# Mixture stage: one-hot lists shared differently between the engines, bias products interleaved, two result planes summed by TensorE

**Profiler page.** How to read it: one execution, slowest core, us unless ns; L and a number is a source line. 1 busy time by engine, 2 the same in 40 slices (tenths; PEclk the granted TensorE clock), 3 DMA queues, 4 the chain that set the end, 5 groups by cost and what they waited for, 6 DMA issues and landing times. The chain is left out here.

```text
span 1694.9 us, 30334 instructions
## 1 busy us (share of the span) xinstructions
PE 1444.8 (85%) x9462; PEld 1154.7 (68%) x9462; DVE 1131.4 (67%) x2796; ACT 986.4 (58%) x2395; POOL 731.6 (43%) x634
## 2 busy tenths in 40 slices
PE   6999999999998479999968899996946677999980
PEld 5888888888887245555537766674736656999970
DVE  6886666656656667777735543436669885888877
ACT  6876666666666257777763343432458785555551
POOL 4776666665664121111000156642225304666653
PEclk9999999999999579999986899997887857999995
DMA  4210000000000343223114368861000054999967
GB/s 143 69 56 21 1 1 1 1 1 1 1 1 1 92 129 78 72 72 82 36 37 134 108 169 233 229 163 70 3 1 1 1 209 127 276 280 281 280 203 246
DMA packets 83330, 165.61 MB, mean 98 GB/s; under 512 B 11969, under 2 KB 54737, under 8 KB 80881
## 3 DMA queue, kind: packets, MB, share of 16 engines
q1 hardware_dynamic: 67680, 131.87, 25.8%
q0 software_dynamic: 15072, 31.76, 7.1%
q10 hardware_dynamic: 432, 0.20, 0.0%
HBM read 129.75 MB, written 33.51 MB: 96 GB/s over the span
## 5 line engine op out<-in xcount | busy, mean ns | idle before, releaser
L308 POOL TENSOR_TENSOR all_ctx<-all_ctx,A_sin 128x512 f32<-128x512 f32 x127 | 169.8, 1337 | 190.6 <-ACT all_ctx L338 190.6
L911 DVE TENSOR_REDUCE B_negmax<-bank 128x2 f32<-128x512 f32 x256 | 165.0, 688 | 51.4 <-PE bank L833 48.8
L760 ACT ACTIVATE B_pr<-bank 128x512 f32<-128x512 f32 x256 | 147.9, 602 | 71.0 <-PE bank L824 68.8
L337 ACT COPY all_ctx<-bank 64x512 f32<-64x512 f32 x127 | 74.1, 583 | 155.6 <-DVE A_qT L542 153.1
L2423 PE MATMUL bank<-F_t,F_w 128*128 128x128 f32 x1264 | 155.9, 278 | 0.4 <-ACT F_t L2318 0.4
L2423 PEld LDWEIGHTS bank<-F_t,F_w 128*128 128x128 f32 x1264 | 149.2, 194 | 0.8 <-issue 0.8
L833 PE MATMUL bank<-B_KS,B_QS 128*128 128x256 bf16 x512 | 103.5, 287 | 18.5 <-DMA B_QS<-spread 14.5
L530 DVE RECIPROCAL A_inverse<-A_total 128x4 f32<-128x4 f32 x64 | 11.3, 176 | 153.4 <-ACT all_ctx L381 153.4
L824 PE MATMUL bank<-B_QS,B_KS 128*128 128x256 bf16 x512 | 99.7, 279 | 12.3 <-DMA B_QS<-B_shift 7.8
L2255 POOL DMA_INDIRECT all_ctx<-rows,F_index x79 | 76.9, 974 | 72.1 <-DVE F_index L2537 48.3
L185 PE MATMUL bank<-A_xT_hi,A_wqk_hi 128*128 128x512 f32 x256 | 106.6, 416 | 0.0
(11 more groups left out here) (435 smaller groups left out, 4318.4 us busy)
## 6 DMA issues: line engine op xcount, KB each, us to landing
F_w<-in_m_wb SPq DMA_DIRECT2D x79, 514.0 KB
C_lines<-in_f_wb SPq DMA_DIRECT2D x18, 608.0 KB, 5.4
BC_up<-in_f_wb SPq DMA_DIRECT2D x14, 608.0 KB, 4.5
spread<-B_part SPq DMA_DIRECT2D x16, 384.0 KB, 2.8
c_acc<-C_zero SPq DMA_DIRECT2D x2, 2304.0 KB
BC_down<-in_f_wb SPq DMA_DIRECT2D x7, 608.0 KB, 5.5
all_ctx<-in_wqk SPq DMA_DIRECT2D x16, 256.0 KB, 2.8
F_w_all<-in_m_w SPq DMA_DIRECT2D x1, 4096.0 KB, 12.9
```

Of the source, the lines that this page charges most:

```text
L308: nc.gpsimd.tensor_tensor(to, to, sin[:, None, :].to_broadcast([P, BG, P]), ALU.mult).then_inc(turned[i], 1)
L760: nc.scalar.activation(pr[h % (2 * HB)][:], s_ps[h % 2][:], ACT.Exp).then_inc(p_ready, 1)
L911: nc.vector.tensor_reduce(negmax[:, :, g], m_ps[g % 2][:], AX.X, ALU.max, negate=True).then_inc(max_ready, 1)
```

**Timings so far.**

| | before |
|---|---|
| median of 3 runs | 1695.79 us (1695.47 to 1697.4) |
| profiled execution | 1696.71 us, its span 1694.9 us |
| mean granted TensorE clock | 0.913 |
| PE busy | 1444.8 us (85%) |
| DVE busy | 1131.4 us (67%) |
| ACT busy | 986.4 us (58%) |
| POOL busy | 731.6 us (43%) |

**Reference program.**

```python
    x = _layernorm(x + _L1_xattn_ref(16, 128, 256, L1_xattn_w, L1_xattn_u, x, ctx_2048), axis=-1)
    x = _layernorm(x + _L1_ffn_ref(x, L1_ffn_norm_w, L1_ffn_gate_w, L1_ffn_gate_b, L1_ffn_w1, L1_ffn_b1, L1_ffn_w2, L1_ffn_b2), axis=-1)
...
        t = xf * jax.lax.rsqrt(jnp.mean(xf * xf, axis=-1, keepdims=True) + EPS) * norm_w
        logits = t @ gate_w.T + gate_b
        vals, idx = jax.lax.top_k(logits, TOP_K)
        gates_k = jax.nn.softmax(vals, axis=-1)
        G = jnp.zeros((M, E), x.dtype).at[jnp.arange(M)[:, None], idx].set(gates_k)
        h = jnp.einsum('mh,eoh->emo', t, w1) + b1[:, None, :]
        a = jnp.minimum(h[..., ::2], LIMIT)
        b = jnp.clip(h[..., 1::2], -LIMIT, LIMIT)
        act = a * jax.nn.sigmoid(ALPHA * a) * (b + 1.0)
        y = jnp.einsum('emi,edi->emd', act, w2) + b2[:, None, :]
        delta = jnp.einsum('me,emd->md', G, y)
        return x + delta.reshape(B, S, H)
```

**Change tried.** All `lines` come to lie in one tile. Of the 16 groups of four, ScalarE makes groups 2, 5, 8, 11, 14 and 15 (24 pairs of instructions in place of 32), and VectorE the ten others (40 in place of 32), group by group in the order in which TensorE multiplies them. ScalarE norms eight of its sixteen rows of X ahead of its lists and eight behind them. TensorE makes three pairs of bias products first, and four more between the list products, behind groups 6, 8, 10 and 12. The table `mine` (which expert owns each tile) is made behind the targets instead of ahead of the list's read. In the tail the sum of planes 2 and 3 is taken from GpSimd: TensorE multiplies each by the identity, 512 columns at a time, into the same bank, and VectorE adds the bank to X, piece by piece.

```diff
@@ -2138,7 +2138,7 @@
     at_k = tT[:, 2:4].rearrange("p n c q t -> p (n c q t)")[:, 0:TOP * B * E].rearrange("p (k b e) -> p k b e", k=TOP, b=B)
-    lines = [room.sb(f"line{j}", [P, TOP * B // 2, P], F32R) for j in range(2)]
+    lines = room.sb("lines", [P, TOP * B, P], F32R)
     apart = [tT[:, 0].rearrange("p c q t -> p (c q) t"), tT[:, 1].rearrange("p c q t -> p (c q) t")]
@@ -2149,7 +2149,7 @@
     back = [w2_room[:, 0:B * D], w2_room[:, B * D:2 * B * D], tT[:].rearrange("p n c q t -> p (n c q t)"),
-            lines[0][:].rearrange("p q t -> p (q t)").bitcast(F32)]
+            lines[:, 0:TOP * B // 2].rearrange("p q t -> p (q t)").bitcast(F32)]
     spare_room = room.early["ctx"]
@@ -2165,6 +2165,7 @@
     x_ps = [room.ps([P, 512]) for j in range(2)]
+    sum_ps = up_ps + y_ps + x_ps
     n_ps = y_ps[0][:, B * E:B * E + E]
@@ -2185,8 +2186,8 @@
         "col_ready line_ready line_act_ready list_made spare_ready index_ready")
-    square_ready, x_summed, pool_summed, dve_normed, act_normed = room.sems(
-        "square_ready x_summed pool_summed dve_normed act_normed")
+    square_ready, x_summed, planes_summed, dve_normed, act_normed = room.sems(
+        "square_ready x_summed planes_summed dve_normed act_normed")
     g_turned, g_copied, b2_made, b2_added = room.sems("g_turned g_copied b2_made b2_added")
@@ -2211,8 +2212,12 @@
 
-    def bk(k, b):
-        return k * B + b
+    QUADS = TOP * B // 4
+    BY_SCALAR = (2, 5, 8, 11, 14, 15)
+    BY_VECTOR = [n for n in range(QUADS) if n not in BY_SCALAR]
+    FIRST_ROWS = B // 2
+    FIRST_B2 = 3
+    B2_AFTER = (6, 8, 10, 12)
 
@@ -2278,10 +2283,6 @@
                     scatter(i - 1)
-            for n in range(len(ENDS)):
-                pool.wait_ge(x_back[n], 16 * TOP)
-                nc.gpsimd.tensor_tensor(back[2][:, columns(n)], back[2][:, columns(n)], back[3][:, columns(n)],
-                                        ALU.add).then_inc(pool_summed, 1)
 
@@ -2293,23 +2294,27 @@
                 nc.scalar.copy(gT[:, n], g_ps[n % 2][0:E]).then_inc(g_copied, 1)
-            for b in range(B):
-                row = X[:, b * D:(b + 1) * D]
-                nc.scalar.activation(row, row, ACT.Identity, scale=rstd[:, b:b + 1],
-                                     bias=offset[:, b:b + 1]).then_inc(x_normed, 1)
+            def norm_rows(some):
+                for b in some:
+                    row = X[:, b * D:(b + 1) * D]
+                    nc.scalar.activation(row, row, ACT.Identity, scale=rstd[:, b:b + 1],
+                                         bias=offset[:, b:b + 1]).then_inc(x_normed, 1)
+
+            norm_rows(range(FIRST_ROWS))
             act.wait_ge(low_ready, 1)
-            for n in range(TOP * B // 8):
+            for n, quad in enumerate(BY_SCALAR):
                 reached(act, line_act_ready, n - 1)
-                at = TOP * B // 2 + 4 * n
                 for q in range(4):
-                    m = nc.scalar.activation(apart[n % 2][:, q], iota, ACT.Square, scale=-1.0, bias=low[:, at + q:at + q + 1])
+                    at = 4 * quad + q
+                    m = nc.scalar.activation(apart[n % 2][:, q], iota, ACT.Square, scale=-1.0, bias=low[:, at:at + 1])
                 m.then_inc(square_ready, 1)
...
                 for q in range(4):
-                    b = (at + q) % B
-                    m = nc.scalar.activation(lines[1][:, 4 * n + q], apart[n % 2][:, q], ACT.Relu,
-                                             scale=minus_ids[:, b:b + 1], bias=ids[:, b:b + 1])
+                    at = 4 * quad + q
+                    m = nc.scalar.activation(lines[:, at], apart[n % 2][:, q], ACT.Relu,
+                                             scale=minus_ids[:, at % B:at % B + 1], bias=ids[:, at % B:at % B + 1])
                 m.then_inc(line_act_ready, 1)
+            norm_rows(range(FIRST_ROWS, B))
 
@@ -2377,21 +2382,23 @@
 
-            for n in range(PAIRS - 1):
-                if n == 4:
-                    pe.wait_ge(slot_ready, 1)
-                    pe.wait_ge(g_copied, 4)
+            for n in range(FIRST_B2):
                 add_b2(n)
-            for k in range(TOP):
-                for b in range(0, B, 4):
-                    pe.wait_ge(col_ready, bk(k, b) // 4 + 1)
-                    if k < 2:
-                        pe.wait_ge(line_ready, bk(k, b) // 4 + 1)
-                    else:
-                        pe.wait_ge(line_act_ready, bk(k - 2, b) // 4 + 1)
-                    for at in range(bk(k, b), bk(k, b) + 4):
-                        m = nc.tensor.matmul(list_ps[:, k], lines[k // 2][:, at - k // 2 * 2 * B], col[:, at], start=(at == 0), stop=(at == TOP * B - 1))
-            m.then_inc(list_made, 1)
+            for quad in range(QUADS):
+                pe.wait_ge(col_ready, quad + 1)
+                if quad in BY_SCALAR:
+                    pe.wait_ge(line_act_ready, BY_SCALAR.index(quad) + 1)
+                else:
+                    pe.wait_ge(line_ready, BY_VECTOR.index(quad) + 1)
+                for at in range(4 * quad, 4 * quad + 4):
+                    m = nc.tensor.matmul(list_ps[:, at // B], lines[:, at], col[:, at], start=(at == 0), stop=(at == TOP * B - 1))
+                if quad == QUADS - 1:
+                    m.then_inc(list_made, 1)
+                if quad in B2_AFTER:
+                    if quad == B2_AFTER[0]:
+                        pe.wait_ge(slot_ready, 1)
+                        pe.wait_ge(g_copied, 4)
+                    add_b2(FIRST_B2 + B2_AFTER.index(quad))
 
@@ -2434,6 +2441,13 @@
                     m.then_inc(down_done, 1)
+            for n, (lo, hi) in enumerate(ENDS):
+                pe.wait_ge(x_back[n], 16 * TOP)
+                for piece in range(lo // 2, hi // 2):
+                    for k in (2, 3):
+                        m = nc.tensor.matmul(sum_ps[piece], ident[:], back[k][:, piece * 2 * D:(piece + 1) * 2 * D],
+                                             start=(k == 2), stop=(k == 3))
+                    m.then_inc(planes_summed, 1)
 
@@ -2515,20 +2529,16 @@
                 dve.wait_ge(low_ready, 1)
-                for k in range(TOP):
-                    for b in range(0, B, 4):
-                        at = bk(k, b)
-                        nc.vector.tensor_tensor(col[:, at:at + 4], iota[:, None, 0:COLS].to_broadcast([P, 4, COLS]),
-                                                high[:, at:at + 4, None].to_broadcast([P, 4, COLS]),
-                                                ALU.is_equal).then_inc(col_ready, 1)
-                        if k < 2:
-                            for n in range(b, b + 4):
-                                at = bk(k, n)
-                                m = nc.vector.tensor_scalar(lines[0][:, at], iota, low[:, at:at + 1], ids[:, n:n + 1],
-                                                            ALU.is_equal, ALU.mult)
-                            m.then_inc(line_ready, 1)
-                nc.vector.tensor_tensor(mine[:], owner[:, :, None].to_broadcast([P, TILES, E]),
-                                        iota[:, None, 0:E].to_broadcast([P, TILES, E]), ALU.is_equal).then_inc(mine_ready, 1)
+                for quad in range(QUADS):
+                    at = 4 * quad
+                    nc.vector.tensor_tensor(col[:, at:at + 4], iota[:, None, 0:COLS].to_broadcast([P, 4, COLS]),
+                                            high[:, at:at + 4, None].to_broadcast([P, 4, COLS]),
+                                            ALU.is_equal).then_inc(col_ready, 1)
+                    if quad in BY_VECTOR:
+                        for at in range(4 * quad, 4 * quad + 4):
+                            m = nc.vector.tensor_scalar(lines[:, at], iota, low[:, at:at + 1], ids[:, at % B:at % B + 1],
+                                                        ALU.is_equal, ALU.mult)
+                        m.then_inc(line_ready, 1)
                 dve.wait_ge(list_made, 1)
@@ -2545,6 +2555,8 @@
                 nc.vector.tensor_tensor(target[:], moved, beyond, ALU.add).then_inc(target_ready, 1)
+                nc.vector.tensor_tensor(mine[:], owner[:, :, None].to_broadcast([P, TILES, E]),
+                                        iota[:, None, 0:E].to_broadcast([P, TILES, E]), ALU.is_equal).then_inc(mine_ready, 1)
 
@@ -2600,11 +2612,12 @@
                                                 ALU.add).then_inc(x_summed, 1)
-                        dve.wait_ge(x_summed, 3 * n + k + 1)
-                    dve.wait_ge(pool_summed, n + 1)
-                    nc.vector.tensor_tensor(X[:, columns(n)], X[:, columns(n)], back[2][:, columns(n)],
-                                            ALU.add).then_inc(x_summed, 1)
-                    dve.wait_ge(x_summed, 3 * n + 3)
+                        dve.wait_ge(x_summed, 2 * n + k + 1 + lo // 2)
+                    for piece in range(lo // 2, hi // 2):
+                        dve.wait_ge(planes_summed, piece + 1)
+                        at = X[:, piece * 2 * D:(piece + 1) * 2 * D]
```

(2 more changed lines are left out.)

**Outcome.** New time over old: 0.9973, so close to no change.

The changed kernel takes 1691.79 us in the median of 10 runs (1690.03 to 1695.09), the kernel before 1697.18 us beside it; the ratio is 0.9973, 95% interval 0.9965 to 0.9982: 4.6 us less by the ratio, 3.1 to 5.9 by its interval. The profiled execution took 1691.16 us with a span of 1689.3 us (before: 1694.9).

The account below looks back on a forecast made before the run. TensorE at the 0.50 clock was taken to bound the list stage, VectorE the tail. Gains of 2.7 us (lists, net) and 1.9 us (tail) sum to 4.6 us, giving 1691.2 us; range 1688.6 to 1694.2.

Parts of the forecast that it names:

- its two main terms: Last stage, the mixture: the list stage ahead of the expert loop gains 2.7 us net, the tail behind it 1.9 us.
- TensorE becomes the limit of the list stage, so the list is read 4.1 us earlier rather than eleven: List stage: at the 0.50 clock sixteen groups of 0.9 us and four bias pairs of 1.76 end near 1404.5.
- The owner table costs 1.46 us in its new place: List stage: VectorE's 1.46 us moves from idle time to behind the targets, ahead of the bias adds releasing the first tile.
- Net 2.7 us from the list stage, carried whole through the loop: List stage gains 2.7 us net; the expert loop, some 230 us with TensorE nearly always busy, shifts forward whole.
- VectorE's adds fall from 2.25 to about 1.4 us each without GpSimd: Tail: adds of 1024 take 2.25 us each while GpSimd adds beside them, about 1.4 without it.
- TensorE comes to the tail cold, loses 1 us at first, and the tail gains 1.9 in the end: Tail: first groups lose about 1 us waiting for 512-column products, later ones win back more as the clock rises: 1.9 gained.
- The way to the other side, a tail at half clock: Half-clock tail costs 1 us, bias products hold lists until the old end, owner table adds 1.46: 1698.2 us; slower 0.06.

**Why the prediction came out right.**

The main cause of the measured gain is the tail. GpSimd's adds of two planes had been blocking VectorE, which sets the pace there; with the sum moved to TensorE the tail fell from 37.40 to 33.42 us. With GpSimd's adds put back beside it, their results unread, the tail took 37.5 us again, and the kernel 0.9993 of the time before (0.9981 to 1.0005) in place of 0.9973.

A smaller part, 1.24 us, came from the new sharing of the one-hot lists (35.82 to 34.58 us up to the first tile).

The forecast of 1691.2 us lies 0.6 from the measured 1691.79, but that is partly luck: its two main terms were off in opposite directions, the list stage by 1.5 us too much, the tail by 2.1 us too little. It was also counted from 1695.79 us, where ten runs of the kernel before gave 1697.18.

- *TensorE becomes the limit of the list stage, so the list is read 4.1 us earlier rather than eleven.* The mechanism held: the chain runs through TensorE up to the read. The size did not: counted from the first one-hot column the read came 2.69 us earlier (28.24 us before, 25.55 after). (In the trace the read stands at 1404.63 us, close to the forecast's 1404.5, only because the lists began 1.36 us earlier there.) A pair of bias products among the lists costs 2.00 us on the chain with its hand-over, not 1.76, and a group 0.91 to 0.96, not 0.9; together 1.3 of the 1.4 us that are missing.
- *The owner table costs 1.46 us in its new place.* Right: with it put back alone, the stretch to the first tile fell from 34.58 to 33.14 us.
- *Net 2.7 us from the list stage, carried whole through the loop.* Measured 1.24 us: the price of the mixed order is the part that the sum had too small. The loop took 232.2 us before and 232.5 after, within the spread of the seven traces (232.08 to 232.71), so it shows neither hiding nor returning any of it.
- *VectorE's adds fall from 2.25 to about 1.4 us each without GpSimd.* Measured 1.24 (2.48 for two). The 2.25 held for one pair only (4.51); the other pair of 1024 took 3.41. It was no slower pace: one add waited until GpSimd's was done.
- *TensorE comes to the tail cold, loses 1 us at first, and the tail gains 1.9 in the end.* The loss came as said: 1.17 us in the first group (4.07 us from its first add to the next group's before, 5.24 after), with 2.15 us of waiting on a first piece that took 3.4. But no later piece was waited for, and the three groups behind it, beside which GpSimd had been adding too, gave back 1.19, 2.10 and 1.81 us; less the 1.17 that is 3.9 us, twice the term. This is the step that was sized worst: VectorE's busy time in the tail fell by 5.60 us (31.68 to 26.08), and TensorE took back 2.15. The adds at 1.24 us and not 1.4 are 0.64 of the 2.1 us that the forecast lacks; where it lost the rest stays open, as it does not divide its sum. The clock's rise is not it: with the owner table alone put back, TensorE stayed at half clock for its first 6 us in the tail, and the tail took 33.79 us.
- *The way to the other side, a tail at half clock.* It did not come in the changed kernel, but part of it is real: with the old lists under the new tail the clock rose, fell once more for 3.5 us, VectorE waited 1.91 us, and the tail took 35.62 us.

The forecast counted the bias products among the lists in TensorE's chain, but did not see that their place is itself a loss. With all seven pairs ahead of the lists, as before the change, the same sharing of the lists takes 30.85 us from the first one-hot column to the first tile in place of 34.58, and the kernel stands at 0.9935 of the time before (0.9910 to 0.9960). The sharing of the lists was worth about 5 us (35.82 to 30.85, the owner table's new place still in it); 3.7 of them went to TensorE's waits for its first groups and to the bias products that then stood in its chain.

The Trainium skill, in "SBUF — State Buffer", section "Who interferes with whom", says that a VectorE instruction with two SBUF inputs contends with a GpSimd instruction that reads SBUF, that the second one to issue blocks until the first is done, and that one with at most one SBUF input, outside VectorE's 2-port modes, does not contend. This case's trace agrees: a 128x2 product went from 0.16 to 1.80 us and ended within 0.02 us of GpSimd's add, while adds that read a bank, where TensorE's products land, kept 0.64 us each. By that rule the gain does not come from TensorE being fast but from GpSimd being quiet.

**What to carry to other kernels.**

Where VectorE sets the pace, work given to GpSimd is not free: look at VectorE's times in the stretch with and without GpSimd beside it, and test it with adds whose results nobody reads. When the engine that ends a stage is relieved, ask which engine is next. In the lists it was TensorE after ScalarE, and then the order of its own work decides: the work that is ready goes first, ahead of the work that still waits for others. A table that fits into an engine's idle time belongs there, and not behind the result that everyone waits for.

**What the runs showed of the hardware.**

- The block is mutual. GpSimd's add of 1024 took 2.35 us where it had begun before VectorE's instruction, which then waited, and 3.38 us in the kernel before, where VectorE's add of 1024 had begun 0.05 us ahead of it.
- The granted clock stayed at 0.50 (1.2 GHz) from 1378.8 to 1404.6 in the changed kernel with TensorE busy for 23.09 of 25.80 us, all on list products of 80 columns and bias products of 16 rows. Just before, from 1376.5 to 1378.8, it had been at 1.00, and the three first pairs of bias products took 3.23 us. With GpSimd's adds put back beside TensorE's sums it was at 0.50 there too, and the three pairs took 5.48 us; the list stage was 34.58 us both times.
- In the changed kernel's tail the granted clock was full from 3.0 us after the first 512-column product on, and a pause of 3.0 us cost nothing there. In the four other runs with these sums it was full after 3.3 to 6.0 us, and in one of them, the old lists under the new tail, it fell again, 1.4 us after a pause of 3.3 us had ended.
- Between list groups a pair of bias products took 2.00 us on the chain, against 1.76 in a row (12.31 us for seven pairs), both at the granted clock of 0.50.
